# Layer-norm rows formed on ScalarE from a factor and a shift, and a one-hot of 96 columns, in a graph layer with attention

### What is the reference?

```python
h = layernorm(x)                          # (x - m) / sqrt(v + eps)
hW = einsum('nd,rde->rne', h, weight)     # 8 relations
m = segment_sum(hW[edge_type, src], dst)  # 212,500 edges sorted by dst
x = x + h @ sl_w.T + sl_b + m / max(deg, 1)
x = x + ffn(layernorm(x))                 # softmax over 64 slices in 8 heads, token attention, output
```

### Which lines change?

In the preparation, the subtraction and scaling of the rows moves from VectorE to ScalarE as x * rstd + shift, with shift = -mean * rstd formed on VectorE. The order of the steps on both engines changes with it: VectorE forms the remainder of the previous group ahead of the aggregation, and ScalarE takes the middle part of the previous group ahead of the root. In the main pass a chunk may span 12 nodes instead of 16, so that the one-hot has 8 x 12 = 96 columns instead of 128, and the products and additions have 192 columns in all instead of 256.

```diff
-LOC = 16
+LOC = 12
+KEYS = R * LOC
+KW = DH * KEYS
+    shift = sb(scope, "p_shift", [P, TPT])
             for i in range(TURNS):
-                if i:
-                    dve.wait_ge(hn_ok, i)
                 dve.wait_ge(x_in[i % XR], (i // XR + 1) * 16)
                 ...
                 if i < EDGE_TURNS:
                     edge_turn(i)
+                if i:
+                    remainder(i - 1)
                 dve.wait_ge(stats_ok, i + 1)
                 ...
                 nc.vector.tensor_scalar(var[:, :], mv[:, :, 1], EPS, None, ALU.add).then_inc(var_ok, 1)
-                if i:
-                    remainder(i - 1)
                 if i == EDGE_TURNS:
                     judge()
                     temperature()
+                dve.wait_ge(std_ok, i + 1)
+                if i:
+                    dve.wait_ge(hn_ok, i)
+                nc.vector.reciprocal(rstd[:, :], std[:, :]).then_inc(rstd_ok, 1)
+                dve.wait_ge(rstd_ok, i + 1)
+                nc.vector.scalar_tensor_tensor(out=shift[:, :], in0=mv[:, :, 0], scalar=-1.0, in1=rstd[:, :],
+                                               op0=ALU.mult, op1=ALU.mult).then_inc(shift_ok, 1)
                 ...
-                dve.wait_ge(std_ok, i + 1)
-                nc.vector.reciprocal(rstd[:, :], std[:, :]).then_inc(rstd_ok, 1)
-                dve.wait_ge(rstd_ok, i + 1)
-                if i >= 2:
-                    dve.wait_ge(rest_ok, i - 1)
-                    dve.wait_ge(hi_ok, i - 1)
-                for k in range(TPT):
-                    e = nc.vector.tensor_scalar(hn[:, i % 2, k, :], x_t[:, i % XR, k, :], mv[:, k, 0:1], rstd[:, k:k + 1],
-                                                ALU.subtract, ALU.mult)
-                e.then_inc(hn_ok, 1)
                 if i:
                     lowest(i - 1)
+            def centred(i):
+                act.wait_ge(shift_ok, i + 1)
+                if i >= 2:
+                    act.wait_ge(rest_ok, i - 1)
+                for k in range(TPT):
+                    e = nc.scalar.activation(hn[:, i % 2, k, :], x_t[:, i % XR, k, :], ACT.Identity,
+                                             bias=shift[:, k:k + 1], scale=rstd[:, k:k + 1])
+                e.then_inc(hn_ok, 1)
             convert(0)
-            deviation(0)
             for i in range(TURNS):
+                if i:
+                    middle(i - 1)
+                deviation(i)
+                centred(i)
+                highest(i)
                 if i + 1 < EDGE_TURNS:
                     convert(i + 1)
-                highest(i)
-                if i + 1 < TURNS:
-                    deviation(i + 1)
-                middle(i)
                 if i < EDGE_TURNS:
                     columns(i)
+            middle(TURNS - 1)
-    spot = sb(scope, "a_spot", [P, CPT, P], BF16)
+    spot = sb(scope, "a_spot", [P, CPT, KEYS], BF16)
-                        count[:, :].rearrange("p (a n) -> p a n", a=1).to_broadcast((P, c1 - c0, P)),
+                        count[:, 0:KEYS].rearrange("p (a n) -> p a n", a=1).to_broadcast((P, c1 - c0, KEYS)),
-                    nc.vector.tensor_tensor(a, a, p_chunk[:, c % BANKS, 0:D].rearrange("p (a l) -> p a l", l=LOC), ALU.add).then_inc(added, 1)
+                    nc.vector.tensor_tensor(a, a, p_chunk[:, c % BANKS, 0:KW].rearrange("p (a l) -> p a l", l=LOC), ALU.add).then_inc(added, 1)
-                            e = nc.tensor.matmul(p_chunk[:, c % BANKS, h * P:(h + 1) * P], rows[:, c, n * D + h * P:n * D + (h + 1) * P],
+                            e = nc.tensor.matmul(p_chunk[:, c % BANKS, h * KEYS:(h + 1) * KEYS], rows[:, c, n * D + h * P:n * D + (h + 1) * P],
```

More of the change, by code:

```diff
@@ L35 @@
 TW = PARTS * D
-assert TURNS * TPT == TILES and MC <= P and R * LOC == P
+KEYS = R * LOC
+KW = DH * KEYS
+assert TURNS * TPT == TILES and MC <= P and KEYS <= P
 PAD_TYPE = 64
@@ L197, in prepare @@
     rstd_ok = sem("rstd_ok")
+    shift_ok = sem("shift_ok")
     hn_ok = sem("hn_ok")
@@ L1184, in build @@
                         spot[:, c0:c1, :],
-                        count[:, :].rearrange("p (a n) -> p a n", a=1).to_broadcast((P, c1 - c0, P)),
-                        keys[:, bass.ds(p * CPT + c0, c1 - c0)].rearrange("p (c a) -> p c a", a=1).to_broadcast((P, c1 - c0, P)),
+                        count[:, 0:KEYS].rearrange("p (a n) -> p a n", a=1).to_broadcast((P, c1 - c0, KEYS)),
+                        keys[:, bass.ds(p * CPT + c0, c1 - c0)].rearrange("p (c a) -> p c a", a=1).to_broadcast((P, c1 - c0, KEYS)),
                         ALU.is_equal).then_inc(built, 1)
```

### What does the profiler show before the change?

How to read it: one execution, slowest core, us unless ns; L and a number is a source line. 1 busy time by engine, 2 the same in 40 slices (tenths; PEclk the granted TensorE clock), 3 DMA queues, 4 the chain that set the end, 5 groups by cost and what they waited for, 6 DMA issues and landing times. The chain is left out here.

```text
span 2591.6 us, 58134 instructions
## 1 busy us (share of the span) xinstructions
PE 2132.6 (82%) x16910; PEld 1756.1 (68%) x16910; DVE 1592.6 (61%) x3998; ACT 913.9 (35%) x2417; POOL 1707.0 (66%) x1798
## 2 busy tenths in 40 slices
PE   1126888888898989989898998989899899986999
PEld 0015777777676777767676776767677677774788
DVE  8974666666666666666665665656566566652322
ACT  3320333434343444444343443434444344433000
POOL 2007777777777777777777777777777777750630
PEclk9997999999999999999999999999999999997899
DMA  6745566666666666666666666666666666653982
GB/s 213 241 182 163 168 188 189 188 189 188 190 189 189 190 188 190 188 191 189 189 189 190 190 189 189 190 188 192 192 188 190 182 197 190 187 154 136 344 285 76
DMA packets 195877, 494.77 MB, mean 191 GB/s; under 512 B 38098, under 2 KB 86363, under 8 KB 193725
## 3 DMA queue, kind: packets, MB, share of 16 engines
q0 software_dynamic: 106624, 327.66, 44.6%
q1 hardware_dynamic: 74781, 149.94, 16.6%
q10 hardware_dynamic: 14112, 12.85, 1.4%
HBM read 419.65 MB, written 70.65 MB: 189 GB/s over the span
## 5 line engine op out<-in xcount | busy, mean ns | idle before, releaser
L1118 POOL DMA_INDIRECT a_rows<-table,a_idx x1666 | 1620.7, 973 | 511.0 <-issue 371.5
L1203 DVE TENSOR_TENSOR acc<-acc,ap_chunk 128x256 f32 x1666 | 696.2, 418 | 632.2 <-PE ap_chunk L1265 567.9
L1265 PE MATMUL ap_chunk<-a_spot,a_rows 128*128 128x128 bf16 x9996 | 749.9, 222 | 270.6 <-DVE acc L1203 107.7
L1265 PEld LDWEIGHTS ap_chunk<-a_spot,a_rows 128*128 128x128 bf16 x9996 | 633.5, 99 | 397.6 <-issue 175.8
L1280 PE MATMUL ap_acc<-w_sb,acc 128*128 128x257 f32 x3136 | 786.1, 394 | 1.1 <-DVE s_sx L717 1.1
L1280 PEld LDWEIGHTS ap_acc<-w_sb,acc 128*128 128x128 f32 x3136 | 577.9, 194 | 71.5 <-issue 1.3
L780 ACT ACTIVATE s_hT<-sp_x 128x256 f32<-128x256 f32 x98 | 37.6, 384 | 698.5 <-PE sp_x L820 513.3
L1183 DVE TENSOR_TENSOR a_spot<-a_count,keys 128x512 bf16<-128x512 bf16 (+1 forms) x392 | 281.4, 719 | 1.9 <-issue 1.2
L787 ACT ACTIVATE s_ex<-s_lg,s_least 128x64 f32<-128x64 f32 x784 | 261.3, 334 | 35.2 <-DVE s_least L745 35.2
L775 ACT ACTIVATE s_xT<-sp_x 128x256 f32<-128x256 f32 x98 | 37.6, 383 | 478.4 <-PE sp_x L833 478.4
L849 PEld LDWEIGHTS sp_tok<-s_xn,s_sw 128*128 128x128 f32 x784 | 149.7, 191 | 65.3 <-issue 47.0
(11 more groups left out here) (157 smaller groups left out, 1547.2 us busy)
## 6 DMA issues: line engine op xcount, KB each, us to landing
mid<-s_sx SPq DMA_DIRECT2D x98, 384.0 KB, 3.5
o_sl<-mid SPq DMA_DIRECT2D x98, 384.0 KB, 6.0
a_rows<-table,a_idx POOLq DMA_INDIRECT x1666
table<-p_parts SPq DMA_DIRECT2D x14, 1344.0 KB, 6.2
s_hrow<-table SPq DMA_DIRECT2D x98, 192.0 KB
p_x<-in_x SPq DMA_DIRECT2D x14, 896.0 KB
s_bs<-in_x SPq DMA_DIRECT2D x98, 128.0 KB
out<-o_ot ACTq DMA_DIRECT2D x98, 128.0 KB, 3.9
```

The lines of the kernel that those rows point to most:

```text
L1118: pool.indirect_dma_start(out=rows[:, c, :], out_offset=None, in_=table, in_offset=bass.IndirectOffsetOnAxis(ap=idx[:, k, c:c + 1], axis=0 ...
L1203: nc.vector.tensor_tensor(a, a, p_chunk[:, c % BANKS, 0:D].rearrange("p (a l) -> p a l", l=LOC), ALU.add).then_inc(added, 1)
L1265: e = nc.tensor.matmul(p_chunk[:, c % BANKS, h * P:(h + 1) * P], rows[:, c, n * D + h * P:n * D + (h + 1) * P], spot[:, c, :], start=(n == ...
```

### How fast was the old version?

| what | value |
|---|---|
| median of 3 runs | 2590.87 us (2587.98 to 2596.62) |
| the profiled execution | 2593.31 us, its span 2591.6 us |
| PE busy | 2132.6 us (82%) |
| DVE busy | 1592.6 us (61%) |
| ACT busy | 913.9 us (35%) |
| POOL busy | 1707.0 us (66%) |
| granted TensorE clock, mean | 0.964 of full |
| main-pass addition on DVE (L1203), 1666 times | 696.2 us, 418 ns each |
| one-hot build on DVE (L1183), 392 times | 281.4 us, 719 ns each |
| chunk products on PE (L1265), 9996 times | 749.9 us |

### What did the forecast say?

The prediction took GpSimd's gathers to bound the main pass and VectorE to be the full engine in the preparation. 2590.9 less 11 us (preparation) and 3 us (main pass) gave 2577 us, range 2560 to 2589 us.

### Did it help?

About level: a run takes 0.26% less time than it did.

The kernel took 2586.29 us (median of 15 runs, 2582.14 to 2590.65), the kernel before, run beside it, 2594.77 us (15 runs). The measured ratio is 0.9974, 95% interval 0.9966 to 0.9982: 0.26% faster, where 0.54% was forecast. (The two medians alone would give 0.9967.

What follows compares the result with a forecast made beforehand.

Steps and rivals of the forecast that it cites:

- That GpSimd sets the pace and waits for nobody: Main pass: GpSimd never truly waits for TensorE or VectorE; its own 946 ns plus 0.30 us idle per gather set the pace.
- The product of 2076 us: Main pass: 1666 gathers at 1.25 us each, out of the 2128 us that pass; the rest is longer gathers.
- It is worth a few us, and I count 3 us: Main pass: gain if shorter VectorE work helps the gathers longer than the median; their cause was unknown; 3 us counted.
- Net about 0.8 us a group, 11 us for 14 groups: Preparation: VectorE sheds 2.35 us of normalisations a group, part comes back through root wait and shift; 11 us gained.
- its wait for the root: Preparation: after the aggregation VectorE must wait about 1.2 us a group for ScalarE's square root, now behind the middle part.
- The way to a slower time: Preparation: ScalarE's chain outlasts VectorE's list, each handover 2 us a group over count; 17 us later, 2608 us; slower 0.07.

### Why was the prediction wrong in its gain?

The kernel became 0.26% faster (2594.77 to 2586.29 us). The forecast was 0.54%, 2577 us, made of 11 us from the preparation and 3 us from the main pass. The time lay inside the range of 2560 to 2589 us, but the way to it was another: the 11 us did not come, and the main pass gave more than was counted. That the second made up for a part of the first is luck.

**The main cause.** The gain is the shorter one-hot build. GpSimd's 1666 gathers set the pace of the main pass, and a gather that starts while VectorE runs an instruction with two operands in SBUF takes longer by what is left of that instruction, less about 0.12 us: under builds a gather took 206 ns more, under additions with one operand in PSUM 1 ns more. The build fell from 719 to 582 ns, the gathers' busy time from 1620.7 to 1614.4 us, and the stretch from first to last gather by 6.3 us. With the one-hot alone the kernel was 0.38% (9.9 us) faster; with the build alone put back to 128 columns in the kernel after, it went from 0.26% faster to 0.57% slower. With the products and additions wide as well it was 0.39% slower still, of which the traces show 1.7 us as longer gathers, so that a share of theirs in the gain is not ruled out. An added two-operand instruction of 684 ns behind 388 builds lengthened the gathers by 76.0 us, a one-operand instruction of 678 ns in the same places by 4.9 us.

**That GpSimd sets the pace and waits for nobody: right.** Its idle time was 511.0 us before and 510.7 us after, although TensorE's chunk products lost 122 us and VectorE's additions and builds 163.5 us. (The product of 2076 us is 1666 times 946 ns plus 0.30 us; with the rounded 1.25 us it would be 2082. Of the 52 us that it leaves of the 2128 us, 44.7 us are longer gathers.)

**"It is worth a few us, and I count 3 us": mis-sized.** The rows showed gathers of up to 1521 ns against a median of 946, and I did not ask what ran beside them. The term measured 6.3 us in the trace of the whole change and 9.9 us with the one-hot alone.

**"Net about 0.8 us a group, 11 us for 14 groups": wrong, it is 0.** The first gather started at 190.0 us before and 189.9 us after. The step that failed is that the cost on ScalarE of the moved work was not priced: I counted only what came off VectorE and its wait for the root. That wait was sized right (1.17 us measured, 1.2 forecast). But seven normalisations take ScalarE 3.55 us, VectorE took 2.35. In the groups where ScalarE also converts edge lists, a group went from 10.8 us (statistics started at 36.69 and 47.49 us) to 12.0 us (34.84 and 46.87), and from the third group to the eighth 3.8 us were lost in all. In the six intervals from the eighth group to the last, without lists, 4.0 us were won, 0.7 us a group and so near the 0.8 us forecast. In the last group, where nothing overlaps, it takes 15.7 us from the statistics to the start of the lowest part instead of 13.4, and the 2.0 us that it led by were gone. Its first and last step, before and then after:

```profile
164.14 2.37 DVE L418 BATCH_NORM_STATS2 p_stats<-p_x 128x6 f32<-128x256 f32 x7
177.57 2.02 DVE L410 TENSOR_TENSOR p_parts<-p_rest,p_parts 128x1785 bf16<-128x1785 f32 x1 [1.76 <-ACT p_parts L499]
...
162.12 2.38 DVE L419 BATCH_NORM_STATS2 p_stats<-p_x 128x6 f32<-128x256 f32 x7
177.79 2.02 DVE L414 TENSOR_TENSOR p_parts<-p_rest,p_parts 128x1785 bf16<-128x1785 f32 x1 [1.76 <-ACT p_parts L507]
```

That the longer normalisations made the groups with lists longer is read from the traces. The one attempt to test it, with the lists converted ahead of the normalisation, brought in a new wait and started the gathers 22 us later, so it decides nothing. The Trainium skill, "ScalarE: Activation LUTs", section Rules for kernel authors, puts an activation with a tile of one column as its bias at about 0.3 us and 0.83 ns an element; for 256 elements I estimate 0.51 us from it. The trace agrees: seven back to back took 3.55 us, 0.507 us each. (One by itself is 0.587 us in its row, as each starts before the one ahead has ended.)

**The way to a slower time, that ScalarE's chain runs longer than VectorE's own list and costs 2 us more a group:** this happened in the groups with edge lists, by 1.1 to 1.6 us in four of the five from the third to the seventh (3.8 us in all), and the other groups paid it back.

**What nobody forecast: the place of the code.** The new preparation has 96 VectorE instructions fewer. With it alone, at 128 columns, the kernel was 0.96% (25 us) slower, though the main pass started within 0.4 us of before and had the same instructions; with 96 empty increments put where VectorE waits for x, it took the time of before (ratio 0.9999). The gathers under builds were each lengthened by 254 ns with the preparation alone, by 206 ns before, and by 195 ns with the increments. At 96 columns the same increments did not help (ratio 0.9983 against 0.9974). Why the place shifts the builds against the gathers was not found out, and how much of it is in the 0.26% stays open.

### What carries over to other kernels?

When an engine that waits for nobody sets the pace, look at the spread of its instruction's durations, and ask what the neighbours run while the long ones last: a quarter fewer columns in an instruction "off the path" were worth 10 us, by length and number of SBUF operands, not by busy share. Moving work to an idle engine shortens a stage only if the chain that hands over between the two gets shorter; price the moved work on its new engine, with its operands. And when half of a change gives a surprise of 1%, put the other code back to its place in the stream with empty instructions before believing it.

### What did the runs show of the hardware?

- A GpSimd gather of 128 rows of 1536 bytes takes 946 ns (949 in some executions). When it starts under a VectorE instruction that reads two operands in SBUF, 0.05 us or more after its start, it takes longer by what is left of that instruction less 0.12 us: up to 1521 ns in the kernel before. Under an instruction of the same size with one operand in PSUM it took 2 ns more.
- Seven activations of 256 columns, with factor and shift from one-column tiles, took ScalarE 3.55 us.
- With the main pass 96 instructions earlier in VectorE's stream the kernel took 25 us more, and with 96 empty ones ahead of it the time of before (ratio 0.9999); 110 more in ScalarE's stream changed nothing (ratio 0.9999).
